# Two-layer post-norm transformer on eight cores: the first data's queue, V's projection in quarters, and the down weights' transform in halves

## The chip, the cores and the metric

The kernel runs on the eight cores of one Trainium2 chip, as one program that every core runs on its own 128 of the 1024 tokens (and on 64 tokens ahead of them, the halo, where the second layer's window needs those). No core waits for another. A core has five engines with an instruction stream each: TensorE (PE: matmuls, out of its own weight loads PEld), VectorE (DVE), ScalarE (ACT), GpSimd (POOL) and SyncE (SP, which here only starts transfers). The metric is the time of one execution in device microseconds, of the slowest core. PE writes its results into PSUM, eight banks of 512 columns each; DVE and ACT read them from there, POOL does not.

## The reference

Two layers, each attention and a feed-forward, each added to its input and normalised (layer norm). Cut to what is computed:

```
x = layernorm(x + attn0(x))      # 16 heads of 16; weights relu(q.k/4 + 0.1) under a causal mask,
                                 # divided by their row sum + 1e-6; out = (weights @ v) @ Wo.T
x = layernorm(x + ffn0(x))       # h = fwht(x*SU_ug)/64; up, gate = h@W_up.T, h@W_gate.T, scaled
                                 # h = fwht(silu(gate)*up*SU_dp)/64; out = h@W_down.T*Wscale_dp*64
x = layernorm(x + attn1(x))      # 32 heads of 64, 8 of keys and values, RMS norm of q and k, rotary
                                 # positions, window of 64, softmax
x = layernorm(x + ffn1(x))       # (silu(x@w_gate.T) * (x@w_up.T)) @ w_down.T
```

`fwht` is a Walsh-Hadamard transform over the last axis (256 or 1024 long), normalised. All in fp32. The input x is 2 x 512 x 256; the hidden size is 1024.

## The kernel before

Each engine's stream is written out by a table of steps, `STEPS`, which `program_steps` builds. Every engine walks through the same table and emits its own part of each step that it has one for; what one engine needs of another is a semaphore. So a step's place in the table is its place on every engine that takes part in it. PSUM banks 0 to 5 are a ring: `claim` hands out the next one and makes PE wait until its last tenant has been read. Banks 6 and 7 are claimed by number, for sums that stay open.

The steps that the change touches:

- `warm` (L346 matmul): PE multiplies zeros, 22 times, into bank 6, until the first data is there.
- `qk0`: the projections of queries (L358) and keys (L363), from `first`, which holds x (transposed) and their weights in two halves along the inner axis. The first half, `first_0`, is the first transfer of SP's queue; the second, `first_1`, is the first of ACT's (L823). PE does all four matmuls of the first half and then those of the second.
- `scores0 m kb`: four matmuls (L394) for one half m of the heads and one block kb of 128 keys, into four ring banks; for kb = 3 four mask matmuls (L388) first. ACT empties two of the banks (L724) and DVE the other two (L864), adding 0.1 and clipping at zero on the way. For kb = 2 POOL masks the halo's part afterwards (L1064).
- `v0 half`: V for two blocks of tokens (four matmuls of 256 columns, L376) into one ring bank; ACT copies the first half's bank (L715), DVE the second's (L851).
- `pv0 m kb`: weights times V (L411), summed over kb in bank 7 - m.
- `turn0`, `at0`, `wo0`: the sums are copied by ACT (L731), turned by PE (L424), divided by the row sums on DVE, turned back by PE (L431, L432), copied by ACT (L735), and multiplied by the output weights (L448) onto x. `ln` normalises (DVE and POOL), `xt` transposes the result, `hada` applies the 256-long transform (L466, L467), and DVE (L922) and ACT copy its two halves to `x_t_hadamard`, which the feed-forward `ffn` reads (L489, and L500 for the down product).
- The down weights get the 1024-long transform folded in, beside all this. POOL makes three levels of it as sums and differences, 12 pieces (L1053, `tree_piece`), eight behind the first mask and four behind the second. `prep_down c` does the 128-long rest on PE for chunks c = 0 to 3 (L475, 512 columns each), `sign_down` scales by signs on ACT (L754), and `scale_down` by the output scale on POOL (L1083). The first down product comes in the third feed-forward step.

Of the kernel before, what the change touches and what calls it, by code (L numbers as in the profile page):

```python
# [19 lines left out]
ALU = mybir.AluOpType  # L20
# [6 lines left out]
P = 128  # L27
# [75 lines left out]
WARM = (22, 4, 5, 4)  # L103
# [15 lines left out]
def program_steps():  # L119
    s = [("warm", WARM[0], 6), ("qk0",), ("scores0", 0, 2), ("v0", 0), ("scores0", 0, 3), ("v0", 1), ("scores0", 0, 0),  # L120
# [28 lines left out]
def post_ln_two_layers(nc, dram, out):  # L149
    with ExitStack() as ctx:  # L150
# [173 lines left out]
        def _(pe):  # L324
# [43 lines left out]
            def v0(half_):  # L368

                if half_ == 0:  # L370
                    load_wait(pe, "w_vo")
                o, done = claim(("v0", half_))
                for t2 in range(2):
                    t = 2 * half_ + t2
                    for kb in range(KB):
                        mm = nc.tensor.matmul(o[:, t2 * C:(t2 + 1) * C], x_t[:, kb, t * P:(t + 1) * P],  # L376
                                              w_vo[:, kb, 0:C], start=kb == 0, stop=kb == KB - 1)
                mm.then_inc(done, 1)
# [18 lines left out]
            def pv0(m, kb):  # L397

                if kb == 0:
                    acc["pv0", m] = claim(("pv0", m), 7 - m)  # L400
                    if m == 0:
                        emptied(pe, ("v0", 0), ("v0", 1))
# [57 lines left out]
            def hada():  # L460
# [3 lines left out]
                for m in range(KB):  # L464
                    o, done = claim(("hada", m))
# [3 lines left out]
            def prep_down(c):  # L469
# [5 lines left out]
                nc.tensor.matmul(o, had[:, 0, :], tree[:, 1, 2 * c:2 * c + 2, :], start=True, stop=True).then_inc(done, 1)  # L475
# [165 lines left out]
            def attn1():  # L641
                for step, i in TENSOR_ORDER:
# [6 lines left out]
                      residual=residual, wo0=wo0, xt=xt, hada=hada, prep_down=prep_down, ffn=ffn, down_halo=down_halo,  # L649
# [6 lines left out]
        def _(sp):  # L656
# [3 lines left out]
            load(first[:, 0], "first_0", dram["first"][:, 0])  # L660
            load(early[:], "early", dram["early"])
# [20 lines left out]
        def _(act):  # L682
# [28 lines left out]
            def v0(half_):  # L711
                if half_ == 0:
                    act.wait_ge(vaug_zero, 1)
                    o, done = take(act, ("v0", 0))
                    nc.scalar.copy(vaug[:, 0:2, :, 0:HD0],  # L715
                                   o.rearrange("p (t h d) -> p t h d", t=2, h=H0)).then_inc(done, 1)
# [30 lines left out]
            def sign_down(c):  # L747

                if c == 0:
                    load_wait(act, "later")  # L750
# [72 lines left out]
            act.dma_start(first[:, 1], dram["first"][:, 1]).then_inc(loaded["first_1"], 16)  # L823
# [5 lines left out]
        def _(dve):  # L829
# [16 lines left out]
            def v0(half_):  # L846
                if half_ == 0:
                    return
                dve.wait_ge(vaug_zero, 1)
                o, done = take(dve, ("v0", 1))  # L850
                nc.vector.tensor_copy(vaug[:, 2:4, :, 0:HD0],  # L851
                                      o.rearrange("p (t h d) -> p t h d", t=2, h=H0)).then_inc(done, 1)
# [56 lines left out]
            def xt(layer, w):  # L909
# [7 lines left out]
                else:  # L917
                    nc.vector.tensor_copy(x2[:, 1, cols], o[:, 0:n]).then_inc(done, 1)

# [99 lines left out]
            def attn1():  # L1019
                for step, i in VECTOR_ORDER:  # L1020
# [3 lines left out]
                      rope_tables=rope_tables, center=center, attn1=attn1)  # L1024
# [17 lines left out]
        def _(pool):  # L1042
# [176 lines left out]
```

## Time and profile before

| | us |
|---|---|
| median of three runs (126.27 to 128.21) | 126.54 |
| the profiled execution | 126.3 |
| its span on the slowest core (core 2) | 124.5 |
| spans of the eight cores | 123.2 to 124.5 |
| PE busy | 111.5 |
| DVE, ACT, POOL busy | 61.1, 53.7, 41.5 |

The span runs from the first to the last instruction of a core; 1.8 us of the execution's time lie around it. A row of the chain of waits is a start, a length, and the work or the wait that the end hung on at that time. A row of the instructions in order of time is a start, a length, the engine, the line, the operation with what it writes and reads, how many were merged, and in brackets how long the engine had been idle and what ended that. Most matmuls in fp32 are two passes, so that four of them count as eight. The rows that matter stand further down.

### The profile page before, as it was taken

How to read it: one execution, taken by the hardware profiler on the slowest of the kernel's cores; microseconds unless marked ns; L12 is line 12 of the kernel's file. 1: busy time of each engine (PE TensorE's matmuls, PEld its weight loads, DVE VectorE, ACT ScalarE, POOL GpSimd, SP SyncE). 2: the span in 40 equal slices, each digit the busy share in tenths (PEclk: the TensorE clock that was granted, in tenths of full speed). 3: DMA queues.
4: the chain of work that ended last, by engine and by line, in shares of the span. 5: the costliest groups of instructions: out<-in, count | busy, mean ns of one | idle time of the engine just before them, and what ended most of it. 6: DMA issues, size and time to landing. Idle time of an engine off the chain costs nothing.

```text
span 124.5 us, 2712 instructions; the slowest of 8 cores (123.2 to 124.5 us)
## 1 busy us (share of the span) xinstructions
PE 111.5 (90%) x1019; PEld 81.1 (65%) x1019; DVE 61.1 (49%) x206; ACT 53.7 (43%) x155; POOL 41.5 (33%) x49
## 2 busy tenths in 40 slices
PE   6999996998978699999989999979999999599960
PEld 2356562444444579998879967559787787299930
DVE  6011526644525312264448975999999620421231
ACT  4001544646162636124323312879799955222100
POOL 0000099999402614200104599333453000100000
PEclk9999999999999999999999999999999999999999
DMA  3999999999989970000000000000000000000001
GB/s 111 265 310 277 309 332 345 284 357 353 324 276 366 337 263 26 5 5 0 0 0 0 5 0 0 0 5 0 5 5 5 0 0 3 0 5 0 0 0 42
DMA packets 2461, 14.38 MB, mean 116 GB/s; under 512 B 272, under 2 KB 528, under 8 KB 1296
## 3 DMA queue, kind: packets, MB, share of 16 engines
q1 hardware_dynamic: 2304, 13.69, 33.8%
q10 hardware_dynamic: 144, 0.52, 1.3%
q8 instruction: 8, 0.13, 0.4%
q14 instruction: 5, 0.04, 0.1%
HBM read 14.08 MB, written 0.13 MB: 114 GB/s over the span
## 4 chain that ended last, share of the span: by engine, by line
PE 68%; issue 15%; DVE 12%; ACT 1%; POOL 1%; POOLq 0%; DVEq 0%
PE psum L489 8%; PE psum L346 6%; PE psum L394 5%; PE psum L631 5%; PE psum L531 5%; PE psum L411 4%; DVE scores_masked L1005 3%; PE psum L616 3%; PE psum L376 3%; PE psum L552 3%; PE psum L509 3%; PE psum L363 3%; PE psum L593 3%; PE psum L500 2%; PE psum L544 2%
## 5 line engine op out<-in xcount | busy, mean ns | idle before, releaser
L1053 POOL TENSOR_TENSOR down_tree<-down_tree 128x512 f32<-128x512 f32 x12 | 14.9, 1274 | 0.1
L796 ACT ACTIVATE probs<-scores_masked,minus_max 128x128 f32<-128x128 f32 x32 | 12.4, 391 | 3.7 <-DVE minus_max L1005 2.8
L1070 POOL TENSOR_TENSOR ln_rstd<-ln_var_eps,minus_half 128x1 f32<-128x1 f32 x4 | 2.2, 552 | 32.1 <-DVE ln_var_eps L886 32.1
L489 PEld LDWEIGHTS psum<-x_t_hadamard,ug 128*128 128x128 f32 x64 | 10.8, 190 | 1.2 <-issue 0.9
L489 PE MATMUL psum<-x_t_hadamard,ug 128*128 128x192 f32 x64 | 11.5, 326 | 0.0
L864 DVE TENSOR_SCALAR weights_t<-psum 128x384 f32<-128x384 f32 (+1 forms) x16 | 7.6, 520 | 6.9 <-PE psum L394 6.8
L724 ACT ACTIVATE weights_t<-psum,minus_threshold 128x384 f32<-128x384 f32 (+1 forms) x16 | 8.0, 550 | 6.8 <-PE psum L394 6.8
L1107 POOL TENSOR_TENSOR rms_inverse_q<-sums_q,minus_half 128x4 f32<-128x4 f32 x8 | 8.0, 1012 | 6.8 <-DVE sums_q L997 5.5
L1005 DVE CUSTOM_DVE_ANT_0 scores_masked<-psum,tables,rms_inverse_q 128x128 f32<-128x128 f32 x32 | 9.3, 346 | 1.7 <-PE psum L593 1.6
L346 PE MATMUL psum<-zeros 128*128 128x512 bf16 x27 | 8.6, 487 | 1.0 <-DVE zeros L1025 1.0
L531 PE MATMUL psum<-x_t_layer,w_q 128*128 128x128 f32 x64 | 8.9, 284 | 0.4 <-ACT x_t_layer L745 0.4
L489 PEld LDWEIGHTS psum<-x_t_layer,ug 128*128 128x128 f32 x64 | 8.0, 192 | 0.9 <-ACT x_t_layer L745 0.6
L489 PE MATMUL psum<-x_t_layer,ug 128*128 128x128 f32 x64 | 8.2, 276 | 0.4 <-ACT x_t_layer L745 0.4
L631 PE MATMUL psum<-w_out,out_t 128*128 128x256 f32 x32 | 8.5, 393 | 0.0
L531 PEld LDWEIGHTS psum<-x_t_layer,w_q 128*128 128x128 f32 x64 | 7.7, 191 | 1.1 <-ACT x_t_layer L745 0.6
L394 PE MATMUL psum<-q_t_by_parity,k_t 32*128 32x384 f32 (+1 forms) x64 | 7.0, 505 | 1.6 <-DVE weights_t L864 1.4
L931 DVE SCALAR_TENSOR_TENSOR hidden<-psum,later_constants,silu_gate 128x192 f32<-128x192 f32 x8 | 3.3, 418 | 9.8 <-ACT silu_gate L772 9.8
L772 ACT ACTIVATE silu_gate<-psum,later_constants 128x192 f32<-128x192 f32 x8 | 3.4, 420 | 9.6 <-PE psum L489 9.6
L1064 POOL TENSOR_TENSOR weights_t<-weights_t,early_constants 128x512 f32<-128x512 f32 x2 | 2.5, 1270 | 14.5 <-ACT weights_t L724 14.5
L411 PE MATMUL psum<-weights_t,v_and_ones 128*32 128x192 f32 (+1 forms) x128 | 6.7, 319 | 0.2 <-issue 0.2
L346 PEld LDWEIGHTS psum<-zeros 128*128 128x128 bf16 x27 | 3.2, 120 | 5.7 <-issue 3.2
L1095 POOL TENSOR_TENSOR square_sums_q<-squares_q 128x128 f32<-128x128 f32 x8 | 3.7, 469 | 7.8 <-ACT squares_q L778 7.4
(130 smaller groups left out, 213.3 us busy)
## 6 DMA issues: line engine op xcount, KB each, us to landing
ug<-in_ug SPq DMA_DIRECT2D x2, 1024.0 KB, 15.6
w_q<-in_w_q SPq DMA_DIRECT2D x2, 1024.0 KB, 24.3
w_out<-in_wout SPq DMA_DIRECT2D x1, 2048.0 KB, 31.5
ug<-in_ug SPq DMA_DIRECT2D x1, 2048.0 KB, 12.9
down_tree<-in_down SPq DMA_DIRECT2D x1, 1024.0 KB, 11.5
w_kv<-in_w_kv SPq DMA_DIRECT2D x1, 1024.0 KB, 19.4
down<-in_down SPq DMA_DIRECT2D x1, 1024.0 KB, 33.3
x_t_and_w_qk<-in_first ACTq DMA_DIRECT2D x1, 512.0 KB, 6.1
```

The source lines that it names most:

```text
L346: mm = nc.tensor.matmul(o, zeros[:], zeros[:].rearrange("p (a n) -> p a n", a=1).to_broadcast([P, 4, P]), start=True, stop=True)
L394: nc.tensor.matmul(o[:, 0:2 * n], k0t[r, m, kb * P:(kb + 1) * P], q0t[r, m, :, NA - n:NA], start=kb < TT - 1, stop=True, skip_group_check= ...
L411: mm = nc.tensor.matmul(o[32 * h4:32 * h4 + 32, i * NA + a0:(i + 1) * NA], vaug[:, kb, 2 * HG * m + HG * i + h4, :], wt[:, m, kb, 2 * i + ...
L489: mm = nc.tensor.matmul(o[:, (1 - u) * wide:(2 - u) * wide], ug[:, kb, n, u, :], x[:, kb, a0:NA], start=kb == 0, stop=kb == KB - 1)
L531: mm = nc.tensor.matmul(o[:, z * OWN:(z + 1) * OWN], w_q1[:, u, kb, z, :], x2[:, kb, HALO:NA], start=kb == 0, stop=kb == KB - 1)
L631: mm = nc.tensor.matmul(o[:, 0:C], a1[:, v % 2, b * n + g, :], wout[:, 2 * u + b, :], start=False, stop=u == NU - 1 and b == 1, skip_group ...
L724: nc.scalar.activation(wt[:, m, kb, g, :, NA - n:NA], o[:, 0:2 * n].rearrange("p (a q) -> p a q", a=2), ACT.Relu, bias=bias0[:]).then_inc( ...
L796: e = nc.scalar.activation(pr[:, u % 2, r, :], sm[:, u % 2, r, :], ACT.Exp, bias=negr[:, u % 2, r:r + 1], scale=-1.0, accum_out=psum1[:, u ...
L864: nc.vector.tensor_scalar(wt[:, m, kb, g, :, NA - n:NA], o[:, 0:2 * n].rearrange("p (a q) -> p a q", a=2), -ATTN_THRESHOLD, 0.0, ALU.add, ...
L1005: m = nc.vector.tensor_tensor_reduce(sm[:, u % 2, r, :], ps[:, r, 0:P], near, rq[:, u % 3, r:r + 1], -MASKED, ALU.add, ALU.min, negr[:, u ...
L1053: nc.gpsimd.tensor_tensor(o[:, :, z, :, cols], a[:, :, 0, :, cols], a[:, :, 1, :, cols], ALU.subtract if z else ALU.add).then_inc(tree_don ...
L1107: nc.gpsimd.tensor_tensor(rq[:, u % 3, :], ss_q[:, u % 2, :], half[:, 0:4], ALU.pow).then_inc(rq_done, 1)
```

## The change

- `first_1` becomes SP's second transfer; ACT issues none.
- `warm` has 16 matmuls instead of 22.
- `v0` is four steps of one block of tokens each (two matmuls), behind the first four score steps, into banks 7 and 6 in turn (those of the V sums), instead of two ring banks. ACT copies blocks 0 and 2, DVE 1 and 3.
- `prep_down c` does 256 of its 512 columns, and a new step `prep_rest c` the others, into the same bank. The eight halves are spread over the steps from the last V sum to the first feed-forward step; before, the four stood behind the output product (two), behind `hada`, and behind the first feed-forward step. For c = 2 the signs are applied by DVE.
- POOL does three tree pieces ahead of the first mask, then six, then three. PE waits for all twelve at the first half of `prep_down 0`.
- `hada`'s second matmul group goes into bank 1 by number.

```diff
-WARM = (22, 4, 5, 4)
+WARM = (16, 4, 5, 4)
...
     s = [("warm", WARM[0], 6), ("qk0",), ("scores0", 0, 2), ("v0", 0), ("scores0", 0, 3), ("v0", 1), ("scores0", 0, 0),
-         ("scores0", 0, 1), ("pv0", 0, 0), ("scores0", 1, 2), ("pv0", 0, 1), ("scores0", 1, 3), ("pv0", 0, 2),
+         ("v0", 2), ("scores0", 0, 1), ("v0", 3), ("pv0", 0, 0), ("scores0", 1, 2), ("pv0", 0, 1), ("scores0", 1, 3), ("pv0", 0, 2),
...
-    s += [("preload", "silu"), ("turn0", 1), ("residual", 0, 0), ("wo0", 0, 0), ("at0", 1), ("wo0", 1, 1), ("wo0", 0, 1),
-          ("ln", 0), ("prep_down", 0), ("prep_down", 1), ("sign_down", 0), ("xt", 1, 1), ("xt", 1, 0), ("scale_down", 0),
-          ("sign_down", 1), ("hada",), ("prep_down", 2), ("scale_down", 1), ("seed", 1, 1), ("seed", 1, 0)]
+    s += [("preload", "silu"), ("prep_down", 0), ("turn0", 1), ("residual", 0, 0), ("wo0", 0, 0), ("at0", 1), ("prep_rest", 0),
+          ("wo0", 1, 1), ("wo0", 0, 1), ("sign_down", 0), ("ln", 0), ("scale_down", 0), ("prep_down", 1), ("prep_rest", 1),
+          ("sign_down", 1), ("prep_down", 2), ("xt", 1, 1), ("xt", 1, 0), ("prep_rest", 2),
+          ("sign_down", 2), ("hada",), ("prep_down", 3), ("scale_down", 1), ("scale_down", 2), ("seed", 1, 1), ("seed", 1, 0)]
...
-            s += [("sign_down", 2), ("prep_down", 3), ("scale_down", 2)]
+            s += [("prep_rest", 3)]
...
+                o, done = claim(("v0", t), 7 - t % 2)
+                for kb in range(KB):
+                    mm = nc.tensor.matmul(o[:, 0:C], x_t[:, kb, t * P:(t + 1) * P], w_vo[:, kb, 0:C], start=kb == 0,
+                                          stop=kb == KB - 1)
                 mm.then_inc(done, 1)
...
+                if m == 0 and kb in (0, 1):
+                    emptied(pe, ("v0", kb), ("v0", kb + 2))
...
-                    o, done = claim(("hada", m))
+                    o, done = claim(("hada", m), 1 if m else None)
...
-                nc.tensor.matmul(o, had[:, 0, :], tree[:, 1, 2 * c:2 * c + 2, :], start=True, stop=True).then_inc(done, 1)
+                nc.tensor.matmul(o[:, 0:C], had[:, 0, :], tree[:, 1, 2 * c, :], start=True, stop=True)
+                acc["prep_down", c] = o, done
+
+            def prep_rest(c):
+
+                o, done = acc["prep_down", c]
+                nc.tensor.matmul(o[:, C:2 * C], had[:, 0, :], tree[:, 1, 2 * c + 1, :], start=True, stop=True,
+                                 skip_group_check=True).then_inc(done, 1)
...
             load(first[:, 0], "first_0", dram["first"][:, 0])
+            load(first[:, 1], "first_1", dram["first"][:, 1])
             load(early[:], "early", dram["early"])
...
-            act.dma_start(first[:, 1], dram["first"][:, 1]).then_inc(loaded["first_1"], 16)
...
+            def sign_down(c):
+
+                if c != 2:
+                    return
+                o, done = take(dve, ("prep_down", c))
+                for i in (2 * c, 2 * c + 1):
+                    last = nc.vector.tensor_scalar(dn0[:, i, :], o[:, (i - 2 * c) * C:(i - 2 * c + 1) * C], sign_dp[:, i:i + 1],
+                                                   None, ALU.mult)
+                last.then_inc(done, 1)
...
+            for _ in range(3):
+                tree_piece(*pieces.pop(0))
...
-                    for _ in range(8 if args[0] == 0 else len(pieces)):
+                    for _ in range(6 if args[0] == 0 else len(pieces)):
                         tree_piece(*pieces.pop(0))
```

What moves, first on PE, from the first score step to the first V sum. `q_t_by_parity,k_t` is a score step, `own_keys_masked` its mask, `w_vo,x_t_and_w_qk` V's projection, `weights_t,v_and_ones` a V sum. Before:

```order
L394 MATMUL psum<-q_t_by_parity,k_t 128x384 x4
L376 MATMUL psum<-w_vo,x_t_and_w_qk 128x256 x4
L388 MATMUL psum<-own_keys_masked,eye_bf 128x256 x4
L394 MATMUL psum<-q_t_by_parity,k_t 128x256 x4
L376 MATMUL psum<-w_vo,x_t_and_w_qk 128x256 x4
L394 MATMUL psum<-q_t_by_parity,k_t 128x384 x8
L411 MATMUL psum<-weights_t,v_and_ones 32x192 x8
```

The same place now:

```order
L393 MATMUL psum<-q_t_by_parity,k_t 128x384 x4
L375 MATMUL psum<-w_vo,x_t_and_w_qk 128x256 x2
L387 MATMUL psum<-own_keys_masked,eye_bf 128x256 x4
L393 MATMUL psum<-q_t_by_parity,k_t 128x256 x4
L375 MATMUL psum<-w_vo,x_t_and_w_qk 128x256 x2
L393 MATMUL psum<-q_t_by_parity,k_t 128x384 x4
L375 MATMUL psum<-w_vo,x_t_and_w_qk 128x256 x2
L393 MATMUL psum<-q_t_by_parity,k_t 128x384 x4
L375 MATMUL psum<-w_vo,x_t_and_w_qk 128x256 x2
L411 MATMUL psum<-weights_t,v_and_ones 32x192 x8
```

The third and fourth score steps, which stood back to back (x8), now have two V matmuls between them and two behind them.

Then PE from the last V sum to the first feed-forward step (`x_t_hadamard,ug`). `down_tree,later_constants` is the down weights' transform, `early_constants,out_sums_t` the turning of the V sums, `early_constants,x_rows` the transposes of x, `x_t_signed` its transform. Before:

```order
L424 MATMUL psum<-early_constants,out_sums_t 128x128 x4
...
L432 MATMUL psum<-early_constants,out_rows 128x128
L448 MATMUL psum<-w_vo,out_t 128x256 x2
L475 MATMUL psum<-down_tree,later_constants 128x512 x2
...
L458 MATMUL psum<-early_constants,x_rows 128x64 x2
...
L467 MATMUL psum<-x_t_signed,later_constants 128x192
L475 MATMUL psum<-down_tree,later_constants 128x512
L489 MATMUL psum<-x_t_hadamard,ug 128x192 x4
L475 MATMUL psum<-down_tree,later_constants 128x512
```

The same place now:

```order
L475 MATMUL psum<-down_tree,later_constants 128x256
L424 MATMUL psum<-early_constants,out_sums_t 128x128 x4
...
L481 MATMUL psum<-down_tree,later_constants 128x256
L448 MATMUL psum<-w_vo,out_t 128x256 x2
L475 MATMUL psum<-down_tree,later_constants 128x256
L481 MATMUL psum<-down_tree,later_constants 128x256
L475 MATMUL psum<-down_tree,later_constants 128x256
...
L458 MATMUL psum<-early_constants,x_rows 128x64 x2
L481 MATMUL psum<-down_tree,later_constants 128x256
...
L467 MATMUL psum<-x_t_signed,later_constants 128x192
L475 MATMUL psum<-down_tree,later_constants 128x256
L496 MATMUL psum<-x_t_hadamard,ug 128x192 x4
L481 MATMUL psum<-down_tree,later_constants 128x256
```

Behind L448 stand three halves in a row (L475, L481, L475). One half is behind `x_t_signed` and one behind the first feed-forward step, where whole ones were.

On POOL, from the first mask (`weights_t`) to the last tree piece. Before:

```order
L1064 TENSOR_TENSOR weights_t<-weights_t,early_constants 128x8x64
L1053 TENSOR_TENSOR down_tree<-down_tree 128x4x128 x4
L1053 TENSOR_TENSOR down_tree<-down_tree 128x2x2x128 x4
L1064 TENSOR_TENSOR weights_t<-weights_t,early_constants 128x8x64
L1053 TENSOR_TENSOR down_tree<-down_tree 128x4x128 x4
```

Now:

```order
L1070 TENSOR_TENSOR down_tree<-down_tree 128x4x128 x3
L1081 TENSOR_TENSOR weights_t<-weights_t,early_constants 128x8x64
L1070 TENSOR_TENSOR down_tree<-down_tree 128x4x128
L1070 TENSOR_TENSOR down_tree<-down_tree 128x2x2x128 x4
L1070 TENSOR_TENSOR down_tree<-down_tree 128x4x128
L1081 TENSOR_TENSOR weights_t<-weights_t,early_constants 128x8x64
L1070 TENSOR_TENSOR down_tree<-down_tree 128x4x128 x3
```

The tree begins ahead of the first mask, and three pieces instead of four stand behind the second.

## Rows read from the trace of the kernel before

**Rows 1.** Page, parts 1 and 2 (slowest core); cores view: core 0.

```profile
PE 111.5 (90%) x1019; PEld 81.1 (65%) x1019; DVE 61.1 (49%) x206; ACT 53.7 (43%) x155; POOL 41.5 (33%) x49
PEclk9999999999999999999999999999999999999999
...
core 0: 123.9 us, clock 0.991
```

**Rows 2.** Chain of waits, 0 to 23 us: start, length, what.

```profile
0.99 7.33 PE psum L346 x22
...
13.91 1.92 PE psum L376 x8
...
18.84 0.89 PE psum L394 x6
...
19.75 0.57 DVE weights_t L864
20.32 0.35 issue
...
22.39 0.17 issue
```

**Rows 3.** In order of time, PE's weight loads, the last nine warm ones.

```profile
6.00 1.82 PEld L346 LDWEIGHTS psum<-zeros 128*128 128x128 bf16 x9 [0.19 <-issue]
```

**Rows 4.** In order of time, PE on core 3 (three rows), then core 7.

```profile
8.50 0.49 PE L358 MATMUL psum<-x_t_and_w_qk 128*128 128x192 f32 x2
...
10.86 0.49 PE L358 MATMUL psum<-x_t_and_w_qk 128*128 128x192 f32 x2
...
109.03 2.92 PE L489 MATMUL psum<-x_t_layer,ug 128*128 128x128 f32 x24 [0.43 <-ACT x_t_layer L745]
...
7.34 0.49 PE L358 MATMUL psum<-x_t_and_w_qk 128*128 128x192 f32 x2
...
107.93 2.92 PE L489 MATMUL psum<-x_t_layer,ug 128*128 128x128 f32 x24 [0.43 <-ACT x_t_layer L745]
```

**Rows 5.** In order of time, issues of transfers on SP.

```profile
0.74 0.38 SPq L658 DMA_DIRECT2D x_t_and_w_qk<-in_first  x1
...
2.11 0.50 SPq L658 DMA_DIRECT2D down_tree<-in_down  x1
```

**Rows 6.** Transfers, size, us to landing: core 3 (two), core 2, core 0.

```profile
x_t_and_w_qk<-in_first ACTq DMA_DIRECT2D x1, 512.0 KB, 7.3
x_t_and_w_qk<-in_first SPq DMA_DIRECT2D x1, 512.0 KB, 7.1
...
down_tree<-in_down SPq DMA_DIRECT2D x1, 1024.0 KB, 11.5
...
down_tree<-in_down SPq DMA_DIRECT2D x1, 1024.0 KB, 12.4
```

**Rows 7.** In order of time, ACT: V's copy, and a 256-column copy.

```profile
15.93 0.58 ACT L715 COPY v_and_ones<-psum 128x512 f32<-128x512 f32 x1 [0.89 <-PE psum L376]
...
28.81 0.38 ACT L700 COPY psum<-x_rows 128x256 f32<-128x256 f32 x1
```

**Rows 8.** In order of time, POOL: the first mask, and the last four pieces.

```profile
15.29 1.27 POOL L1064 TENSOR_TENSOR weights_t<-weights_t,early_constants 128x512 f32<-128x512 f32 x1 [14.45 <-ACT weights_t L724]
...
27.69 4.96 POOL L1053 TENSOR_TENSOR down_tree<-down_tree 128x512 f32<-128x512 f32 x4
```

**Rows 9.** Chain of waits, 34 to 47 us; last row: in order of time, DVE.

```profile
34.67 0.49 ACT out_sums_t L731
...
37.45 0.33 ACT out_t L735
...
42.07 0.32 issue
...
43.93 0.86 PE psum L475 x2
...
43.96 0.36 DVE L922 COPY x_t_hadamard<-psum 128x192 f32<-128x192 f32 x1 [1.91 <-PE psum L467]
```

More of the change, by code:

```diff
@@ L366, in qk0, with v0 @@
                             mm.then_inc(done, 1)
-            def v0(half_):
-                if half_ == 0:
+            def v0(t):
+                if t == 0:
                     load_wait(pe, "w_vo")
[L372 to L377, printed above, removed]
+                o, done = claim(("v0", t), 7 - t % 2)
+                for kb in range(KB):
+                    mm = nc.tensor.matmul(o[:, 0:C], x_t[:, kb, t * P:(t + 1) * P], w_vo[:, kb, 0:C], start=kb == 0,
+                                          stop=kb == KB - 1)
                 mm.then_inc(done, 1)
@@ L401, in pv0 @@
                     if m == 0:
-                        emptied(pe, ("v0", 0), ("v0", 1))
                         pe.wait_ge(ones_set, 1)
                 o, done = acc["pv0", m]
+                if m == 0 and kb in (0, 1):
+                    emptied(pe, ("v0", kb), ("v0", kb + 2))
                 emptied(pe, ("scores0", m, kb, 2), ("scores0", m, kb, 3))
@@ L648, in _ @@
                       at0=at0,
-                      residual=residual, wo0=wo0, xt=xt, hada=hada, prep_down=prep_down, ffn=ffn, down_halo=down_halo,
+                      residual=residual, wo0=wo0, xt=xt, hada=hada, prep_down=prep_down, prep_rest=prep_rest, ffn=ffn, down_halo=down_halo,
                       attn1=attn1)
@@ L709, in qk0, with v0 @@
                 last.then_inc(done, 1)
-            def v0(half_):
-                if half_ == 0:
+            def v0(t):
+                if t % 2 == 0:
                     act.wait_ge(vaug_zero, 1)
-                    o, done = take(act, ("v0", 0))
-                    nc.scalar.copy(vaug[:, 0:2, :, 0:HD0],
-                                   o.rearrange("p (t h d) -> p t h d", t=2, h=H0)).then_inc(done, 1)
+                    o, done = take(act, ("v0", t))
+                    nc.scalar.copy(vaug[:, t, :, 0:HD0], o[:, 0:C].rearrange("p (h d) -> p h d", h=H0)).then_inc(done, 1)
             def scores0(m, kb):
@@ L747, in sign_down @@
             def sign_down(c):
+                if c == 2:
+                    return
                 if c == 0:
@@ L844, in qk0, with v0 @@
                 nc.vector.tensor_copy(k0t[:, 1, :], o).then_inc(done, 1)
-            def v0(half_):
-                if half_ == 0:
+            def v0(t):
+                if t % 2 == 0:
                     return
                 dve.wait_ge(vaug_zero, 1)
-                o, done = take(dve, ("v0", 1))
-                nc.vector.tensor_copy(vaug[:, 2:4, :, 0:HD0],
-                                      o.rearrange("p (t h d) -> p t h d", t=2, h=H0)).then_inc(done, 1)
+                o, done = take(dve, ("v0", t))
+                nc.vector.tensor_copy(vaug[:, t, :, 0:HD0], o[:, 0:C].rearrange("p (h d) -> p h d", h=H0)).then_inc(done, 1)
             def scales():
@@ L918, in xt @@
                     nc.vector.tensor_copy(x2[:, 1, cols], o[:, 0:n]).then_inc(done, 1)
+            def sign_down(c):
+                if c != 2:
+                    return
+                o, done = take(dve, ("prep_down", c))
[3 more added lines that the diff above has]
+                last.then_inc(done, 1)
             def hada():
@@ L1023, in _ @@
             do = dict(qk0=qk0, v0=v0, scores0=scores0, turn0=turn0, scales=scales, ln=ln, xt=xt, hada=hada, ffn=ffn,
-                      rope_tables=rope_tables, center=center, attn1=attn1)
+                      sign_down=sign_down, rope_tables=rope_tables, center=center, attn1=attn1)
             nc.vector.memset(zeros[:], 0.0).then_inc(zeros_set, 1)
```

## The prediction

> **What bounds the kernel now.** I read the page first: which engine is full, and at which clock. TensorE (PE) is busy 90% of the span and its granted clock is 9 tenths or more in all 40 slices [rows 1], so nothing is to be had from the clock of the bulk; time falls only where PE does less, or stops waiting. Next the chain of waits. From 0.99 us to 23 us it is PE almost without a break: 22 matmuls on zeros that keep PE busy until the data is there, the projections, scores and V; it leaves PE for two holes [rows 2]. The first score step of a pair ends at 18.84 + 0.89 = 19.73 us and the next begins at 20.32 + 0.35 = 20.67, a hole of 0.94: two of its four banks are still being emptied by VectorE (DVE) and ACT. After the first V sums stands a hole of 0.17. From 34 to 47 us the chain shows PE waiting for ScalarE (ACT) twice, and then two transforms of the down weights standing on the chain itself, one of 0.86 ahead of the first feed-forward step and one like it behind that step [rows 9]. Then I asked whether time won early reaches the end. Cores 3 and 7 answer: core 3 starts its projections 8.50 - 7.34 = 1.16 us after core 7 and begins the last feed-forward 109.03 - 107.93 = 1.10 us after it [rows 4]. So the rest of the program is a shift, and gains ahead of 47 us are worth their full size.
>
> **Part 1: six warm matmuls fewer, the second half of the first data on the same queue.** The late warm matmuls follow each other at 0.2125 us ((1.82 - 0.12) / 8, 0.12 being one load [rows 3]); that is 512 columns at 2.4 GHz. The first 13 took 6.00 - 0.99 = 5.0 us [rows 2, 3], so they ran mostly at the lower level, 1.2 GHz, and the change cuts behind the rise on this core. Where the rise comes later, the matmuls behind it still run at the upper level, so six of them are worth the same: 6 x 0.2125 = **1.28 us**. This holds if the data is there when the 16 end. On core 3 that is 8.50 - 1.28 = 7.22 us. Its two halves were issued at 0.74 [rows 5] on two queues and landed 7.1 and 7.3 later [rows 6], at 7.84 and 8.04: so with both in flight together the first would be 0.6 late. On one queue the first half has nothing beside it. Were the 1 MB moved in the same total time, half of it would be in near 0.74 + 7.3 / 2 = 4.4 to 5 us and all of it near 8.0; the second half is wanted only behind the passes of the first, 10.86 - 8.50 = 2.36 us later [rows 4], at 9.6. I take no wait. The constants and V's weights come behind it as before, since the bytes ahead of them are the same. The issues on SP (0.38 to 0.50 each [rows 5]) move back by one; the queue behind them has work waiting, so this costs nothing; without that cover it would be 0.4 us on loads that are wanted microseconds later.
>
> **Part 2: V in quarters between score steps.** The matmuls are the same: 8 passes in 1.92 us [rows 2], so a quarter is 4 passes, 0.96. What moves is where they stand. Half of V no longer follows scores (0,2) at 1.92 us; a quarter follows each of the four first score steps, and the quarters sit in the banks of the V sums, so they take no turn in the six-bank ring. The hole of 0.94 gets 0.96 of work; the hole of 0.17 has another quarter ahead of it and a whole V-sum group, so both go: 0.94 + 0.17 = 1.11. Against it: three places now have 0.96 where 1.92 stood or nothing. There a score step needs the two first banks of the step before it, which come free 0.02 + 0.57 + 0.35 = 0.94 after its end [rows 2]. So each could show 0 to 0.1 us; I take 0.1 together, **1.0 us** won, with bounds 0.7 and 1.1. The copies out of the quarters become twice as many: a 128x256 ACT copy is 0.38, the 128x512 one 0.58 [rows 7], 0.18 more on ACT, and about as much on DVE. ACT stood idle 0.89 before that very copy [rows 7], which hides it; without the idle time the 0.18 would come once on the bank hand-over. The first V sum waits for the third quarter's copy, and PE has a score step and a quarter (0.89 + 0.96) to do in the meantime.
>
> **Part 3: the down weights' transforms in halves.** There are four of 0.86 [rows 9], eight halves of 0.43 to 0.48 (the lower is half of 0.86, the upper a 256-column V matmul, 1.92 / 4). Where they go, in this order. One half while ACT copies the V sums (0.49 from 34.67 [rows 9]): hidden. One while ACT copies the turned output (0.33 from 37.45 [rows 9]): 0.43 to 0.48 in a gap of 0.40, 0.05 lost. Three in the layer norm's wait, where two whole ones stood: hidden. One between the transposes and the transform of x, where the wait and its issue last to 42.07 + 0.32 = 42.39 [rows 9]: hidden. One behind that transform: before, a whole one (0.86) stood there; but the feed-forward needs DVE's copy, which ends at 43.96 + 0.36 = 44.32 [rows 9], so the first feed-forward step can begin between 44.37 and 44.32 + 0.35 = 44.67, not at 43.93 + 0.86 = 44.79: 0.1 to 0.4 won. The last stands behind the first step, 0.43 to 0.48 where 0.86 stood: 0.38 to 0.43 won. Together 0.5 to 0.8, less 0.05; I take **0.65 us**, bounds 0.4 and 0.8. The two scalings moved from ACT to DVE stand there ahead of the copy for the feed-forward; at about 0.4 each (two of 0.38, as the 256-column ACT copy) they begin once their half is done, ahead of 42.39, and end near 43.2; the copy's input is ready only at 43.93.
>
> **Part 4: POOL.** Three tree pieces go ahead of the first mask, and PE now wants the whole tree behind its last V sum instead of 4 us later. The down weights land at 2.11 + 11.5 = 13.6 us on core 2 [rows 5, 6]. POOL's work from first mask to last piece took 27.69 + 4.96 - 15.29 = 17.36 [rows 8]; started at the landing, with the pieces on either side of the masks, it ends at 31.0. PE comes there at 34.67 - 1.28 - 1.0 = 32.4. On core 0 the weights land 12.4 after issue [rows 6], 0.9 later: 31.9, still ahead. Zero, with 0.5 to 1.4 us of cover. The first mask has more: it ends near 13.6 + 3 x 1.24 + 1.27 = 18.6, and it is wanted only by the third V sum, two score steps and two V sums behind the step that began at 20.67 and should begin near 18.4.
>
> **Sum.** 1.28 + 1.0 + 0.65 = 2.93 us. The profiled execution took 126.3 us (span 124.5 and 1.8 around it), 0.24 below the median of 126.54; it gives **123.4 us**. By the bounds 2.38 to 3.18 it is 123.1 to 123.9, and with 0.3 for one execution against another 122.8 to 124.2.
>
> **A rule against it.** With PE 90% busy the granted clock of this core stays at 9 tenths or more in every slice, and the lowest mean of the eight cores is 0.991 [rows 1]. The Trainium skill (TensorE: Matmul & The Clock Gate, Part 1: The HAM clock gate) says that dense matmuls on three or more cores of a die bring that die to 13/16 of the clock; this trace does not agree, with 0.991 at the least. By that rule, an estimate from its ratio, PE's busy time would grow by 3/13 of 111.5, 26 us, and the time would be near 149 instead of 123.4.
>
> **Rivals.**
> (a) The hole in the scores only moves. If emptying is the limit rather than the order, PE waits at the next step for the same banks, and part 2 wins nothing: 126.3 - 1.93 = 124.4. Against it: two emptyings of 0.57 [rows 2] are 1.14 on each engine, a step with its quarter is 1.85, and ACT idles [rows 7]. Chance 0.13.
> (b) The tree is late. PE waits at the first transform half with the turning of the V sums queued behind it, where before the tree had 4 us more. With the weights or POOL 1 to 2 us later than reckoned, 0.5 to 1.5 us are lost: 123.9 to 124.9. For it: the cover is 0.5 on core 0. Against it: POOL's work is the same and starts earlier. Chance 0.12.
> (c) The other side: one queue feeds the start more slowly. If it moved no faster than when it shared the engines, core 3's first half would land at 7.84 and the second up to 7.1 later, 14.9, against 9.6: up to 5.3 us of waiting, in which PE's clock may fall again. From a landing at 12.5 on (2.9 us late) the kernel is slower than before; at 14.9 it is 126.3 - 2.9 + 5.3 = 128.7. More likely, 1 to 2 us: 124.4 to 125.4. Against it: the two halves landed within 0.2 us of each other [rows 6], as sharers of the same engines would. Chance 0.07.
> (d) The granted clock comes down under the denser load. The lower level shows only in the first 13 matmuls: 5.0 us [rows 2, 3] where 13 x 0.2125 = 2.8 would do. Each such stretch inside the program would cost 2.2 us: 125.6 with one, 130 with three. The granted clock shows none behind the start [rows 1]. Chance 0.02.
>
> **Numbers.** The forecast has 0.66. Two per cent, about what a measurement of this kernel tells from no change, is a line at 124.0. Nearly nine in ten of the forecast lie below it (0.58), and a third of (b): faster 0.62. The rest of the forecast, (a), most of (b) and half of (c) are within: 0.33. Slower: 0.05, from (c) and (d). The range 122.6 to 125.4 holds the forecast, (a), (b) and the mild part of (c).
>
> **What would show it.** Part 1: projections begin 1.28 us earlier on each core straight behind the sixteenth warm matmul, with no wait named for the first data. Part 2: no DVE piece in the chain between the second and the fourth score step; first V sum 2.1 to 2.3 us earlier. Part 3: only one half on the chain behind the first feed-forward step, which starts some 2.5 us earlier. Part 4: no wait at the first half of the transform. The prediction is wrong if PE idles at the first data, if the chain passes through POOL ahead of 33 us, or if the last feed-forward starts less than 2.4 us earlier.

## The result, and the profile after

The change takes 126.19 us (median of 20 executions) against 126.75 for the kernel before, and the ratio is 0.9896, with an interval from 0.9865 to 0.9927: about 1.3 us faster, where 2.9 were forecast. A ratio is of fast executions alone: this one leaves out one execution of each kernel near 140 us (in that of the change two cores run at a granted clock of 0.81 almost throughout) and all those over 1.5% above their kernel's fastest (nine of the change, four of the kernel before); with only the 140 us ones left out, as in the times below, the medians are 126.03 and 126.74, just 0.7 us apart. The profiled execution took 124.67 us with a span of 122.9. From the page of the change:

```profile
PE 111.7 (91%) x1021; PEld 82.5 (67%) x1021; DVE 62.4 (51%) x209; ACT 53.4 (43%) x154; POOL 41.6 (34%) x49
PEclk9999999999999999999999999958999999999997
```

PE is as busy as before, but in two slices, near 80 us, the clock stands at 5 and 8 tenths (the 7 in the last slice is the end of the program); in [rows 1] all forty were 9. The cores view (span, mean granted clock) says that this is not on every core:

```profile
core 2: 122.0 us, clock 0.981
core 3: 121.8 us, clock 1.000
core 4: 120.9 us, clock 1.000
core 5: 122.9 us, clock 0.980
core 6: 122.9 us, clock 0.995
```

The slowest two are core 5, with a low clock, and core 6, with a high one. So two things hold them up. The chain of waits of core 5 (start, length, what), early part:

```profile
11.47 0.86 PE psum L393 x8
12.32 1.06 PE psum L375 x4
...
16.38 1.06 PE psum L375 x4
17.44 0.86 PE psum L393 x8
18.30 1.06 PE psum L375 x4
19.36 0.79 PE psum L411 x16
...
31.67 0.93 issue
```

The hole between score steps [rows 2] is gone, and a quarter of V stands there. At 31.67 PE waits 0.93 us. In order of time, core 6, first PE and then POOL:

```profile
31.23 0.65 PE L411 MATMUL psum<-weights_t,v_and_ones 128*32 128x128 f32 x16
33.58 0.67 PE L475 MATMUL psum<-down_tree,later_constants 128*128 128x256 f32 x2 [1.70 <-issue]
...
15.86 3.71 POOL L1070 TENSOR_TENSOR down_tree<-down_tree 128x512 f32<-128x512 f32 x3 [15.02 <-DMA down_tree<-in_down]
...
29.63 3.86 POOL L1070 TENSOR_TENSOR down_tree<-down_tree 128x512 f32<-128x512 f32 x3
```

L475 is the first half of the down weights' transform; it starts 1.70 late, 0.09 behind POOL's last tree piece (29.63 + 3.86 = 33.49). Core 6 kept its clock until its last 1.3 us. The third view is that of stretches on core 5 (busy time of each engine, then the granted clock):

```profile
core 5: us, PE busy (x) PEld busy (x) DVE busy (x) ACT busy (x) POOL busy (x), PEclk, DMA share, GB/s
5.30:80.39 75.09, 70.78 (x579) 50.56 (x577) 39.20 (x121) 30.92 (x77) 34.83 (x35) 1.00 0.57 178
80.40:83.80 3.40, 3.29 (x53) 2.88 (x54) 2.94 (x17) 1.91 (x9) 1.01 (x1) 0.50 0.00 0
83.82:121.30 37.48, 33.34 (x382) 27.50 (x380) 18.38 (x72) 19.30 (x67) 5.49 (x8) 1.00 0.01 2
```

For 3.4 us TensorE ran at 1.2 GHz instead of 2.4. The place is the second attention: a stretch where PE has short pieces between softmax steps of DVE and ACT (a lull). PE's waits there, on the same core, in order of time; the third ends just behind the fall:

```profile
77.78 0.36 PE L583 MATMUL psum<-tables,square_sums_q 128*128 128x4 f32 x2 [0.24 <-ACT v_rows L798]
...
79.00 0.63 PE L608 MATMUL psum<-early_constants,probs 128*128 128x128 f32 x4 [0.24 <-DVE sums_q L1014]
...
80.51 1.12 PE L623 MATMUL psum<-probs_t,v_rows 128*64 128x64 f32 x16 [0.55 <-ACT probs_t L813]
```

To keep accounts I take, on each core, the time from the first projection to the start of the last feed-forward pass [rows 4]. In the kernel before it is 100.52 to 100.59 on cores without a disturbance (108.57 - 8.05 on core 0). In the change it is 99.21 to 99.23 on cores 0, 3, 4 and 7, 99.80 on core 1 (waited at the first data, and 0.31 for the tree), 100.37 on core 2 (clock fallen once: 1.15 more), 100.98 on core 6 (waited for the tree: 1.76 more), 101.07 on core 5 (both: 1.85 more). The projections start at 6.83 in the mean of the cores, before at 8.12. So a core where nothing goes wrong has won about 1.29 + 1.31 = 2.6 us, and the slowest of the eight is a core where something did.

### The profile page after: what moved, and what is told of

Read it like the earlier page. It is cut to its first block, busy times and chain, and to the rows that moved or that the text cites. A ratio compares the mean times of both kernels' runs of the same rounds, so it can differ in the third digit from the quotient of the medians.

```text
span 122.9 us, 2721 instructions; the slowest of 8 cores (120.9 to 122.9 us)
## 1 busy us (share of the span) xinstructions
PE 111.7 (91%) x1021; PEld 82.5 (67%) x1021; DVE 62.4 (51%) x209; ACT 53.4 (43%) x154; POOL 41.6 (34%) x49
## 4 chain that ended last, share of the span: by engine, by line
PE 75%; issue 14%; DVE 6%; POOL 1%; ACT 1%; POOLq 1%; DVEq 0%
PE psum L496 9%; PE psum L538 7%; PE psum L638 6%; PE psum L393 5%; PE psum L347 5%; PE psum L623 4%; PE psum L600 4%; PE psum L411 4%; PE psum L375 3%; PE psum L608 3%; PE psum L559 3%; PE psum L516 3%; PE psum L364 3%; PE psum L507 2%; PE psum L551 2%
## 5 line engine op out<-in xcount | busy, mean ns | idle before, releaser
L1070 POOL TENSOR_TENSOR down_tree<-down_tree 128x512 f32<-128x512 f32 x12 | 15.1, 1280 | 14.2 <-DMA down_tree<-in_down 14.1
L538 PE MATMUL psum<-x_t_layer,w_q 128*128 128x128 f32 x64 | 9.4, 295 | 0.5 <-DVE x_t_layer L925 0.5
L347 PE MATMUL psum<-zeros 128*128 128x512 bf16 x21 | 7.0, 501 | 1.0 <-DVE zeros L1042 1.0
L948 DVE SCALAR_TENSOR_TENSOR hidden<-psum,silu_gate 128x128 f32<-128x128 f32 x8 | 2.3, 292 | 8.0 <-ACT silu_gate L781 8.0
L638 PEld LDWEIGHTS psum<-w_out,out_t 128*128 128x128 f32 x32 | 5.5, 190 | 0.9 <-issue 0.3
## 6 DMA issues: line engine op xcount, KB each, us to landing
ug<-in_ug SPq DMA_DIRECT2D x2, 1024.0 KB, 14.5
```

Source lines behind the costliest of these rows:

```text
L347: mm = nc.tensor.matmul(o, zeros[:], zeros[:].rearrange("p (a n) -> p a n", a=1).to_broadcast([P, 4, P]), start=True, stop=True)
L538: mm = nc.tensor.matmul(o[:, z * OWN:(z + 1) * OWN], w_q1[:, u, kb, z, :], x2[:, kb, HALO:NA], start=kb == 0, stop=kb == KB - 1)
L638: mm = nc.tensor.matmul(o[:, 0:C], a1[:, v % 2, b * n + g, :], wout[:, 2 * u + b, :], start=False, stop=u == NU - 1 and b == 1, skip_group ...
L1070: nc.gpsimd.tensor_tensor(o[:, :, z, :, cols], a[:, :, 0, :, cols], a[:, :, 1, :, cols], ALU.subtract if z else ALU.add).then_inc(tree_don ...
```

## The experiments

**First row: remove each loss.** Four kernels on one chip. `fill` puts 16 matmuls on zeros into the lull; they add zero to an open sum (whose first matmul, the residual's, now stands ahead of them). `late` gives the tree 2 us more.

```diff
# e1_fill, e3_both, e4_before_fill (that one on the kernel before)
-("sums_q", 3) ... ("turn_p", 0) ... ("pv1", 0) ... ("turn_p", 2) ... ("sums_q", 6)
+("fill", 3), ("sums_q", 3) ... ("fill", 3), ("turn_p", 0) ... ("fill", 6), ("pv1", 0) ... ("fill", 2), ("turn_p", 2) ... ("fill", 2), ("sums_q", 6)
# e2_late, e3_both
-("preload", "silu"), ("prep_down", 0), ("turn0", 1), ... ("at0", 1), ("prep_rest", 0), ("wo0", 1, 1), ("wo0", 0, 1),
+("preload", "silu"), ("turn0", 1), ... ("at0", 1), ("prep_down", 0), ("wo0", 1, 1), ("wo0", 0, 1), ("prep_rest", 0),
```

> The changed kernel with 16 small matmuls on zeros added in the second attention, where PE waits (ahead of sums_q 3, turn_p 0, pv1 0, turn_p 2, sums_q 6); they add zero to the open output sum. Theory clock: the granted clock falls in that sparse stretch on some cores, and the slowest core is mostly such a core. Then the fillers keep it up, no core's mean clock is under 0.985, and the time falls from about 126.2 to 124.4 to 125.0. Theory tree (PE waits for the down weights' tree on the cores where they land late): the time stays within 0.4 us of the changed kernel, since the fillers do nothing for it. Theory small gain (the parts were simply over-priced, on every core): no change, or 0.3 us slower by the fillers.

> The changed kernel with the first half of the first down transform moved from ahead of the turning of the V sums to behind at0 1, and its other half into the layer norm's wait: PE wants POOL's tree some 3.5 us later. Theory tree: the wait of 0.3 to 1.7 us on the late cores goes, those cores gain as much, and the spread between cores shrinks; the time falls by 0.3 to 0.8 us. Theory clock: no more than 0.3 us, since the slowest core is one whose clock fell. Theory small gain: no change.

> Both edits at once. If clock and tree are the whole of what is missing, 123.4 to 124.2, and all cores within 1.5 us of each other, at 0.985 or more. If the parts were over-priced, it stays above 124.6 with every core at full clock and no wait for the tree.

> The kernel before with the same 16 fillers. Theory clock says that the kernel before mostly escapes the fall (its profiled run shows none), so within 0.3 us of before: 126.2 to 126.8, with the executions at 127 to 128.3 gone if those were falls of the clock too. If the fillers gained as much here as in the changed kernel, the fall would not be what sets the two kernels apart.

Measured against the kernel before on that chip: e1 126.16 us, ratio 0.9846 [0.9775, 0.9916]; e2 125.54, 0.9805 [0.9703, 0.9908]; e3 125.81, 0.9811 [0.9752, 0.987]; e4 128.22, 1.001 [0.997, 1.005]. The times are not those hoped for, and the reason is a stretch that this chip shows and the first one did not. Stretches of core 2 in e4:

```profile
48.00:50.00 2.00, 2.00 (x13) 1.91 (x12) 0.42 (x1) 0.69 (x2) 1.01 (x1) 1.00 0.00 0
51.00:65.00 14.00, 13.50 (x59) 11.70 (x59) 5.38 (x22) 3.82 (x8) 0.55 (x1) 0.81 0.01 2
66.00:80.00 14.00, 13.99 (x140) 10.82 (x139) 10.79 (x31) 4.82 (x15) 10.43 (x13) 1.00 0.00 1
```

In the feed-forward of the profiled executions cores 2 and 3 run at 0.81 for 15.1 us and cores 6 and 7 for 5.5 to 6.5, in all four kernels. One of these cores was the slowest in 29 of 30 executions, and it costs them 2.3 and 1.1 us between the two marks (101.6 and 100.4 to 100.5 in e3 instead of 99.28). The undisturbed cores 0, 1, 4 and 5 answer the question. Call one core in one execution a core-run, and count a fall where its mean clock is 0.985 or less. Their clock fell in 9 of 24 core-runs of e2, in none of 94 of e1, e3 and e4 (22, 24 and 48). Their median span is 121.7 with fill, 121.3 with fill and late. With late no core waits for the tree: PE reaches L475 at 33.7 to 35.0, POOL ends at 29.9 to 33.2, always ahead of it. So both losses are real and both can be removed; whether they were what held the *time* was left open by the 0.81.

**Second row: the parts, on another chip.**

```diff
# e6_parts23: the change with part 1 undone        # e7_part1: the kernel before with part 1 alone
-WARM = (16, 4, 5, 4)                              -WARM = (22, 4, 5, 4)
+WARM = (22, 4, 5, 4)                              +WARM = (16, 4, 5, 4)
# first_1 on ScalarE's queue                       # first_1 on SP's queue
```

> The change itself again, to stand beside the others of this row on one chip. Theory (fall of the clock in the second attention): where the chip shows no 0.81 in the feed-forward stretch, cores without a fall span 121.8, cores with one 122.5 to 124.3, and at least one core in half of the runs falls; 125.5 to 126.5 us. On a chip whose cores 2, 3, 6 and 7 run at 0.81 in the feed-forward, 126 to 127 us, cores 2 and 3 last. Rival (no clock: the gain is simply 1.3 us smaller): all cores 0.2 to 0.5 slower than 121.8, alike, without a fall.

> The change with its first part undone (22 warm matmuls, the second first transfer on ScalarE's queue again). Projections start at 8.1 as before; V in quarters and the halves are in. Theory: projection to last feed-forward pass 99.2 as in the change on a core without a wait for the tree, so 1.33 less than before; the wait for the tree at the first half of the down transform shrinks by 1.28, as the first product of down weights lands no later while PE arrives 1.28 later, to 0 to 0.5 on every core; cores without a fall of the clock span 122.9 (124.2 less 1.33). If the fall in the second attention hangs on where that stretch stands after the rise of the clock, it comes about as often as in the change. Rival (the halves and quarters gain little, it is the start that gave 1.3): 99.9 or more between the two marks.

> The kernel before with the first part of the change alone (16 warm matmuls, both first transfers on SP's queue). Theory: projections start 1.28 earlier with a wait for data of at most 1.1 on one or two cores, the distance from projection to last feed-forward pass stays 100.5; no wait for the tree; cores without a fall span 122.9 (124.2 less 1.28). If falls hang on the place of the second attention after the rise of the clock, they come as seldom as in the kernel before, since rise and stretch both move by about 1.3; if they come from a denser stretch ahead, also seldom. Rival (one queue feeds the start slower): over 1.0 of wait at the first projection on most cores and 124.2 as before.

> The change with the first down half behind the output product and 16 zero matmuls in the second attention, again, beside the change itself. Theory: no fall to 0.50 in the second attention on any core, no wait for the tree; cores 121.2 to 121.7 where the feed-forward runs at full clock; against the change itself on the same chip 1 to 2 us less where no core runs at 0.81, 0.3 to 0.8 less where cores 2 and 3 do. Rival (the falls cost nothing at the end): within 0.3 us of the change.

In all but one execution each of e5 and e8, and in all six of e7, two or four cores stood at 0.81 almost throughout, so these three have no ratio; the single times are 124.25 (e5, where 125.5 to 126.5 was expected) and 123.60 (e8), beside a median of 126.3 for the kernel before. The clean one is e6: 127.06 us, ratio 1.0033 [1.0008, 1.0058]. Parts 2 and 3 won about 1.2 between the marks on each core without a fall (99.28 to 99.39), no core waited for the tree, and yet the kernel was not faster than before, but 0.3% slower. Core 0 of its profile:

```profile
6.04:81.13 75.09, 71.78 (x583) 50.89 (x581) 39.37 (x119) 30.71 (x77) 34.70 (x35) 1.00 0.53 176
81.14:87.96 6.82, 6.48 (x68) 6.06 (x68) 5.28 (x24) 3.75 (x18) 1.46 (x2) 0.50 0.01 1
```

6.82 us at the lower level: 101.91 between the marks, 2.6 more than its neighbours. Mean clocks of 0.985 or less stood in 46 of 104 core-runs of e6, against 9 of 134 for the kernel before beside it. Those cores span 124.4 in the median, the others 122.1. In e7 I had expected falls "as seldom as in the kernel before"; they came in 9 of 24 core-runs of cores 0, 1, 4 and 5, on all four in the profiled run (with the other cores at 0.81). So part 1 alone brings falls, and so do parts 2 and 3 without it; e8, with fill, had none in 36.

What do these have in common? The clock's rise is the moment at which it first goes from 1.2 to 2.4 GHz, during the warm matmuls. In each of these kernels the fall begins 75.09 us after it (the two tables above: 5.30 to 80.39, 6.04 to 81.13). I took for each profiled core the distance D from the first score step of the second attention to that point. Of 64 cores (nine profiled runs without fill, those of the third row included, cores at 0.81 from the start left out) 17 fell, and these are exactly those with D between 6.44 and 7.54; the other 47 have 4.32 to 6.35 or 7.66 to 8.62. The place in this band also sets the length: the six falls with D up to 6.77 last 6.83 us, the eleven from 6.89 on 3.41. The kernel before has 4.58 to 5.81 on its eight cores.

The warm matmuls ahead of the rise run at half speed, so a core whose clock rises 1 us later starts its projections only 0.5 later (kernel before, cores 7 and 3: rise at 4.25 and 6.58, projections at 7.34 and 8.50); 22 matmuls and the old order keep D under the band. Each us that the change saves between rise and lull adds 1 to D. With 1.3 saved (e6, e7) the cores with the highest D are in the band, with 2.6 those with the lowest; a wait for the tree can take D down into it again.

**Third row: a prediction from that.** If only the place counts, 12 more useless matmuls ahead of everything must remove the falls.

```diff
# e9_warm28: the change with                       # e10_parts23_fill: e6 with the fill steps
-WARM = (16, 4, 5, 4)                              # e12_part2: the kernel before with the four
+WARM = (28, 4, 5, 4)                              #   v0 steps alone
```

> The change with 28 warm matmuls in place of 16, so 12 more (2.55 us of useless work ahead of the projections). Theory (place of the lull): on every core that fell so far the clock fell 75.09 after its rise, and 6.6 to 7.5 after the first score of the second attention; on no core did it fall where that distance was under 6.35 or over 7.6. Here the scores come 2.55 later after the rise, the distance is 4.3 to 6.1 as in the kernel before, so no core falls and none waits for the tree: cores 123.1 to 123.9, 125.2 to 125.8 us. That is below the kernel with 22 warm matmuls and the same rest (127.06), though it does 1.28 us more, and about the time of the change itself. Rival (the falls come from the denser work ahead, not from its place): falls as often as with 22, cores with one at 125.3 to 126.7, 128.3 us.

> The kernel with 22 warm matmuls, the second first transfer on ScalarE's queue, V in quarters and the halves (parts 2 and 3), and 16 zero matmuls in the second attention. Theory: without them it took 127.06, with the clock fallen to 0.50 on two to six cores of eight in each run; with them no core falls, cores 121.7 to 122.4, 124.1 to 124.5 us where no core runs at 0.81. Rival (the falls do not set the time): 126.5 us or more.

> The change itself, to stand beside the others on one chip. Theory: where no core runs at 0.81, 125.5 to 126.5 us, in each run at least one core with a clock of 0.972 to 0.982 among the slowest; where cores run at 0.81 for the whole program, about 140 us. Rival (a plain smaller gain): the same time with all cores within 0.5 us of each other.

> The kernel before with V's projection in quarters alone. Theory: projection to first V sum 0.8 to 0.9 shorter than before, no wait for the tree, projection to last feed-forward pass 99.65 against 100.55 (the halves bring the rest, 0.45); the distance that decides falls is 5.2 to 6.9, so few cores fall; 125.3 to 125.8 us. Rival (the quarters gain their whole 1.3 and the halves nothing): 99.25 between the marks. Rival (the quarters only move the hole): 100.3 or more.

e9: 126.20 us (125.94 to 126.28), ratio 0.9977 [0.9958, 0.9997]; no fall in 96 core-runs, D 4.4 to 5.7. The mechanism held; the time is 0.4 above my bound, since I had reckoned the slowest core from cores whose clock rises early. With 1.28 us more of useless work it stands to its chip's kernel before by 0.998, e6 on another chip by 1.003; besides the six matmuls, e6 has the second transfer on ScalarE's queue. e10: 125.01, ratio 0.9898 [0.988, 0.9916], no fall in 40 core-runs; the same parts without the zero matmuls had 1.0033, on the other chip. Three of its cores had D of 6.74 to 7.14, inside the band. Core 4 at the point where it would have fallen:

```profile
6.77:81.84 75.07, 72.44 (x593) 51.55 (x591) 38.61 (x121) 30.81 (x77) 34.71 (x35) 1.00 0.52 171
81.85:85.26 3.41, 3.41 (x68) 3.15 (x68) 3.34 (x18) 2.65 (x12) 1.44 (x2) 1.00 0.00 0
```

Over all runs with fill nine profiled cores stood in the band and none fell. e10 missed its expected 124.1 to 124.5 for the same reason as e9: the cores whose clock rises late (core 4: projections at 8.58) span 123.2. e11, the change itself: ratio 0.9927 [0.9881, 0.9973] from three executions of twelve, as the first time; in each the slowest core has a mean clock of 0.972 to 0.980. e12 is the clearest miss: 128.15 us, ratio 1.0146 [1.0123, 1.017] from three executions of six, where 125.3 to 125.8 was expected. Part 2 did its work (99.65 to 99.75 between the marks, 0.87 less than before), and made the kernel slower: D reached 6.55 and 6.90 on two cores. Core 6:

```profile
76.00:81.40 5.40, 4.85 (x80) 2.89 (x78) 5.20 (x25) 4.12 (x18) 2.62 (x4) 1.00 0.00 0
81.42:88.24 6.82, 6.27 (x68) 5.84 (x68) 5.50 (x24) 3.75 (x17) 1.48 (x3) 0.50 0.02 4
```

One core in eight with such a fall is enough, since the time is that of the slowest. So a small gain can do most harm: it brings cores into the band at its low end, where a fall is twice as long. The band had been stated for e9 as 6.6 to 7.5, ahead of the third row; its 22 cores without fill keep to that, but for two that fell at 6.44 and 6.55.

## Why the prediction was right and wrong

**Part 1 was right in size.** Projections start 1.29 earlier in the mean, 1.28 was forecast. "No wait named for the first data" failed on single cores. Core 1 of the change:

```profile
7.04 0.59 PE L359 MATMUL psum<-x_t_and_w_qk 128*128 128x192 f32 x2 [1.06 <-DMA x_t_and_w_qk<-in_first]
```

Its clock had risen early, at 3.77, so its 16 matmuls were done at 5.98; and its first half of the data was in at 7.0, where 4.4 to 5 had been reckoned. Core 1 was not the slowest core, so that rival (c) did not set this time.

**Part 2 was 0.87 instead of 1.0**, inside its bounds (e12). A quarter stands on the chain with 1.06, not 0.96: 0.40 more for the four, which the sum did not hold (its 0.1 was for the hand-over of banks). Shorter score steps give 0.17 of it back (three at 0.86, where 0.89, 0.93 and 0.93 stood). The mark I gave, the first V sum 2.1 to 2.3 earlier, failed: on core 0 it moved from 21.43 to 19.85, 1.58, of which 0.93 is the start; the second hole, 0.16, closes only behind that V sum. Rival (a) is out.

**Part 3 was about 0.45 instead of 0.65** (1.31 less 0.87), inside its bounds too. On core 0 of the change, in order of time:

```profile
41.38 0.59 PE L475 MATMUL psum<-down_tree,later_constants 128*128 128x256 f32 x2
42.09 1.54 PE L496 MATMUL psum<-x_t_hadamard,ug 128*128 128x192 f32 x8
43.46 0.59 PE L481 MATMUL psum<-down_tree,later_constants 128*128 128x256 f32 x2
43.89 2.76 PE L496 MATMUL psum<-x_t_hadamard,ug 128*128 128x192 f32 x16
```

From the projections the first step starts 34.97 later, before 35.96 (44.01 - 8.05), so 0.12 beyond part 2; the second step 36.77 against 38.12, the rest. That the first step "starts some 2.5 us earlier" was 1.92 on this core (42.09 against 44.01).

**Part 4 failed: rival (b), 0.12, occurred.** The tree's own length was right: 17.4 reckoned, 33.49 - 15.86 = 17.63 measured on core 6. What was wrong was its start and PE's arrival. The issue of the down weights, which part 1 pushed back by one on SP, moved from 2.11 [rows 5] to 2.6 to 3.0, and I had booked that at nothing because it falls "on loads that are wanted microseconds later": this one was wanted at once. On core 6, the transfer and its issue:

```profile
down_tree<-in_down SPq DMA_DIRECT2D x1, 1024.0 KB, 12.7
...
3.04 1.00 SPq L665 DMA_DIRECT2D down_tree<-in_down  x1
```

The weights landed at 15.7 and not 13.6 to 14.5; of the 1.62 by which the tree ended behind the 31.87 reckoned for core 0, 0.93 is the issue and 0.3 the transfer. PE was there at 31.88 and not 32.4, as I had taken its arrival from core 2, the last of the eight. The cover of 0.5 to 1.4 became a wait of 0.3 to 1.7 on three of eight cores.

**What failed most is that the sum took the clock as given.** "Nothing is to be had from the clock of the bulk" was read from [rows 1]; it was also true that much could be lost, and rival (d) got 0.02, as a matter of denser load. It was not density: e9 has the same dense program, later, and no fall. It was where a lull stands after the rise, and any gain ahead of it moves it. "The rest of the program is a shift" [rows 4] is the sentence that broke: a shift of 1.1 between cores left D within 4.6 to 5.8; one of 2.6 against the rise did not. A stretch cost 1.15 for 3.4 us at 1.2 GHz and 2.6 for 6.8, where I had 2.2; with several chances in eight cores it met the slowest core in 16 of the 19 executions of the change without the 0.81, by that core's mean clock of 0.972 to 0.982. The last feed-forward pass began 2.0 earlier in the mean of the cores, under the 2.4 that the prediction named as a sign of being wrong.

**With the losses removed one execution comes near the forecast time**: 123.60 us with fill and late, beside 126.3 for the kernel before; 123.4 was forecast. It is one execution, so not an interval, and parts 2 and 3 are 0.34 short of their sum. On the chip with 0.81 in the feed-forward that version stands to the kernel before by 0.9811 [0.9752, 0.987]. That it beats the change itself is not shown: beside it stand only 123.60 and 124.25, one execution each.

**The rule weighed.** 0.81 did show, in the feed-forward of a chip that the forecast had not seen, in the kernel before with zero matmuls (e4) as in the change with the edits of e1 to e3. The Trainium skill (TensorE: Matmul & The Clock Gate, Part 1: The HAM clock gate) has three dense cores bring the whole die to 13/16; the level agrees, 0.81, but the profiles have cores 2 and 3 there while cores 0 and 1 stay at 1.00. In two executions, of e12 and e1, all four cores of a die had a mean clock of 0.81 to 0.85. On the chip of the result it is not why the gain fell short: one execution of 20 of either kernel took some 140 us. On the chips of the second and third row it does not weigh alike: cores at 0.81 almost throughout, and some 140 us, came in 15 of 19 executions of the change and in 7 of 41 of the kernel before. By warm matmuls, other differences aside, it was 26 of 31 executions with 16, 10 of 65 with 22 and none of 12 with 28. Why is open; over all executions on these two chips the median is 139.4 for the change, and 126.4 and 126.8 for the kernel before. The Trainium skill (TensorE: Matmul & The Clock Gate, A second HAM failure mode: psum-queue depth-cycling) says that short idle times between groups of matmuls can make the clock drop and return. The lull agrees: 0.50 there, 1.00 where zero matmuls fill it.

What stays open: why the kernel before has falls in 9 of 134 core-runs beside the second row and 17 of 180 beside the third, though none of its profiled cores has D in the band; such a core would have to reach the lull at least 0.6 us sooner after its rise than these (5.81 against 6.44), and no profile shows one. How much the tree alone costs the time was not separated either: e1 against e3 is within their intervals.

## What to carry to other kernels

A gain ahead of a stretch in which TensorE idles in pieces moves that stretch against the clock's rise; before booking it, find in the trace every stretch with short idle times and ask what 1 to 3 us at half clock there would cost the slowest core. A few matmuls on zeros in PE's waits of such a stretch cost nothing measurable (e4: 1.001 [0.997, 1.005]), and with them no clock fell there in 170 core-runs. And a cover of under 1 us, reckoned from two cores, is none: set the latest landing of all cores against the earliest arrival, and count every issue that is pushed back on the queue.

## What the runs showed of the hardware that was not expected

- The clock's fall is tied to its rise: 75.09 us behind it on each of 17 cores in seven profiled runs. (Of four cores that ran at 0.81 and fell, three did so there too, one at 85.33.)
- Useful work taken away can make a program slower: V in quarters saved 0.87 us on each core without a fall, and the kernel took 1.0146 of the time before, since a fall of 6.83 us met the slowest core. Useless work can take the falls away: none in 96 core-runs with 28 warm matmuls, 46 of 104 with 22 (e9, e6).
- The granted clock has a value of 0.81 for 15.1 us on two cores and 5.5 to 6.5 on two others, the same pairs in four kernels on one chip, with the other four cores at 1.00.
